# Expert stage of a hybrid block: gelu chunks ahead of the next group's up weights

### Which function is being tuned?

```python
topk_w, topk_idx = jax.lax.top_k(router_probs, K)          # K = 2 of E = 8
topk_w = topk_w / jnp.sum(topk_w, axis=-1, keepdims=True)
for e in range(E):
    h = jax.nn.gelu(flat_x @ w_fc[e], approximate=False)   # 4096 x 256 @ 256 x 1024
    out = out + combine[:, e:e + 1] * (h @ w_proj[e])      # 4096 x 1024 @ 1024 x 256
```

### Which lines change?

On ScalarE `fc_upper` takes a range of halves. The order in a group was: both halves of fc_hi of the next group, gelu 0, pj_hi 1, gelu 1, y of the group before, gelu 2, gelu 3, x_hi, load, pj_hi 0 of the next group. It becomes: pj_hi 1, gelu 0, y, gelu 1, fc_hi 0, gelu 2, fc_hi 1, gelu 3, x_hi, load, pj_hi 0. On VectorE both halves of fc_lo stood ahead of chunk 0; now the first stands behind chunk 1 and the second at the end, behind x_lo. On TensorE the wait for both halves of fc_lo ahead of `up` goes; in the first block the first two matmuls wait for the halves of fc_hi, and the fifth and sixth for those of fc_lo.

```diff
-            def fc_upper(g, par):
+            def fc_upper(g, par, parts=range(DH)):
                 e = expert_of(g)
                 landed = act.value_load(table[0:1, 2, bass.ds(g.at, 1)], min_val=16, max_val=16 * E)
...
-                for a in range(DH):
+                for a in parts:
                     copy(fc_hi[par][:, a, :], w_ffn[:, bass.ds(e, 1), a * DFF:(a + 1) * DFF].rearrange("p a f -> p (a f)"),
                          fc_hi_ready)
...
                 planned(act, g)
-                if after is not None:
-                    fc_upper(after, 1 - par)
+                proj_upper(g, 1)
                 gelu(g, 0)
-                proj_upper(g, 1)
-                gelu(g, 1)
                 if before is not None:
                     outputs(before, 1 - par)
+                gelu(g, 1)
+                if after is not None:
+                    fc_upper(after, 1 - par, range(0, 1))
                 gelu(g, 2)
+                if after is not None:
+                    fc_upper(after, 1 - par, range(1, DH))
                 gelu(g, 3)
...
-            def fc_lower(g, par, e):
-                for a in range(DH):
+            def fc_lower(g, par, e, parts=range(DH)):
+                for a in parts:
...
                 planned(dve, g)
-                if after is not None:
-                    fc_lower(after, 1 - par, expert_of(after))
                 hidden(g, 0)
                 hidden(g, 1)
                 if after is not None:
+                    e = expert_of(after)
+                    fc_lower(after, 1 - par, e, range(0, 1))
                     slot_meta(after)
                 hidden(g, 2)
                 hidden(g, 3)
                 if after is not None:
                     x_lower(after)
+                    fc_lower(after, 1 - par, e, range(1, DH))
...
                 pe.wait_ge(x_lo_ready, g.n + 1)
-                pe.wait_ge(fc_lo_ready, g.n * 2 + 2)
...
                         for hh in range(DH):
+                            if f == 0 and w is fc_hi[par] and n < DH:
+                                pe.wait_ge(fc_hi_ready, g.n * 2 + hh + 1)
+                            if f == 0 and w is fc_lo[par]:
+                                pe.wait_ge(fc_lo_ready, g.n * 2 + hh + 1)
                             ins = mm(hidden_in(g, c)[:, f % 2, :], w[:, hh, f * P:(f + 1) * P], m[:, hh, 0:g.parts * P],
```

### What does the profiler show before the change?

One profiled execution on the slowest core, in us unless ns is written; L12 is line 12 of the kernel. 1 busy time (PEld: TensorE's weight loads), 2 busy tenths in 40 slices (PEclk: granted clock), 3 DMA queues, 4 the chain that ended last, 5 costly groups with the idle time before them and its releaser, 6 DMA issues.

```text
span 735.8 us, 15751 instructions
## 1 busy us (share of the span) xinstructions
PE 641.7 (87%) x4828; PEld 615.7 (84%) x4828; DVE 528.0 (72%) x1249; ACT 403.6 (55%) x696; POOL 429.0 (58%) x333
## 2 busy tenths in 40 slices
PE   0497999999940899998998989999798999899983
PEld 0385888888830899998998989999798999899973
DVE  8764578778767787878777856786876677777771
ACT  1803677667522466574664646566555575647631
POOL 5002226777575366685666665667575567756754
PEclk9997999999975899999999997999998899999997
DMA  9805752222336436431322131213131223222302
GB/s 344 262 0 200 258 173 74 89 96 91 102 110 180 119 100 172 144 54 23 52 44 39 31 56 31 52 23 60 23 52 33 38 45 49 35 45 31 59 8 29
DMA packets 37644, 63.00 MB, mean 86 GB/s; under 512 B 3696, under 2 KB 32944, under 8 KB 36400
## 3 DMA queue, kind: packets, MB, share of 16 engines
q0 software_dynamic: 13296, 18.00, 14.0%
q1 hardware_dynamic: 14816, 34.52, 13.6%
q10 hardware_dynamic: 9440, 9.36, 5.0%
HBM read 36.98 MB, written 24.89 MB: 84 GB/s over the span
## 4 chain that ended last, share of the span: by engine, by line
PE 72%; DVE 12%; issue 6%; ACT 3%; ACTq 2%; POOL 1%; DMA 1%; DVEq 1%; POOLq 0%
PE psP L1575 13%; PE psT L1558 13%; PE psO L1575 12%; PE psV L1558 6%; PE psG L1558 6%; PE psG L1428 4%; PE psV L1438 3%; DVE fc_lo L1273 3%; PE psT L1418 2%; PE psS L1543 2%; PE psT L1447 2%; PE psS L1473 1%; DVE gst L904 1%; PE psS L1471 1%; ACT fc_hi L671 1%
## 5 line engine op out<-in xcount | busy, mean ns | idle before, releaser
L628 POOL TENSOR_TENSOR pj_lo<-w_ffn,pj_hi 128x1024 fp32r<-128x1024 f32 x78 | 199.3, 2555 | 129.6 <-ACT pj_hi L671 118.8
L1273 DVE TENSOR_TENSOR fc_lo<-w_ffn,fc_hi 128x1024 fp32r<-128x1024 f32 x78 | 139.1, 1822 | 91.4 <-ACT fc_hi L671 91.4
L671 ACT ACTIVATE pj_hi<-w_ffn 128x1024 fp32r x78 | 82.5, 1058 | 114.7 <-PE psO L1575 98.3
L618 POOL DMA_INDIRECT out<-y,add_id x71 | 111.0, 1564 | 51.0 <-POOL add_id L611 27.7
L1575 PE MATMUL psP<-pj_hi,h_hi 128*128 128x256 f32 x312 | 95.2, 305 | 18.3 <-DVE h_lo L1273 18.1
L671 ACT ACTIVATE fc_hi<-w_ffn 128x1024 fp32r x78 | 78.3, 1051 | 38.3 <-issue 38.3
L1575 PE MATMUL psP<-pj_lo,h_hi 128*128 128x256 f32 x312 | 91.1, 292 | 0.0
L1575 PE MATMUL psP<-pj_hi,h_lo 128*128 128x256 f32 x312 | 90.7, 291 | 0.0
L1575 PEld LDWEIGHTS psP<-pj_hi,h_hi 128*128 128x128 f32 x312 | 62.9, 202 | 20.0 <-DVE h_lo L1273 16.2
L582 POOL DMA_INDIRECT slots<-rows,slot x64 | 63.6, 993 | 19.1 <-issue 13.4
L1575 PE MATMUL psO<-pj_hi,h_lo 128*128 128x256 f32 x256 | 73.7, 288 | 0.0
(11 more groups left out here) (284 smaller groups left out, 1638.4 us busy)
## 6 DMA issues: line engine op xcount, KB each, us to landing
w_ffn<-in_w_ffn SPq DMA_DIRECT2D x8, 2048.0 KB, 8.2
xg<-slots ACTq DMA_DIRECT2D x31, 265.0 KB, 2.9
xc<-in_x_ch SPq DMA_DIRECT2D x4, 1024.0 KB, 8.4
out<-x SPq DMA_DIRECT2D x16, 256.0 KB
x<-in_x_tok SPq DMA_DIRECT2D x1, 3072.0 KB, 24.5
slots<-fill SPq DMA_DIRECT2D x9, 265.0 KB, 4.5
out<-y,add_id POOLq DMA_INDIRECT x71, 4.0
w_in<-in_w_in SPq DMA_DIRECT2D x1, 1024.0 KB, 13.4
```

The lines of the kernel that those rows point to most:

```text
L618: nc.gpsimd.indirect_dma_start(out_d, bass.IndirectOffsetOnAxis(ap=add_id[par][:, s:s + 1], axis=0), y[par][:, s, :], None, compute_op=ALU ...
L628: nc.gpsimd.tensor_tensor(pj_lo[:, 4 * a:4 * a + 4, :], w_ffn[:, bass.ds(e, 1), (2 + a) * DFF:(3 + a) * DFF].rearrange("p a (c d) -> p (a ...
L671: nc.scalar.activation(out, src, ACT.Copy, **kw).then_inc(done, 1)
L1273: v.tensor_tensor(out, whole, upper.bitcast(F32), ALU.subtract).then_inc(done, 1)
```

### How long did it take before?

| what | us |
|---|---|
| three timed runs | 740.51, 742.47 (median), 743.84 |
| profiled execution, its time | 737.61 |
| profiled execution, span | 735.8 |
| mean granted clock of TensorE, whole span | 0.940 |
| expert stage, from the first up matmul to the end of the last down half | 242.1 to 724.9 |
| PE, DVE, ACT, POOL busy | 641.7, 528.0, 403.6, 429.0 |

### What happened to the run time?

Change in run time: -2.8%.

The changed kernel takes 721.16 us (median of 10 runs, 719.11 to 721.97), the kernel before in the same measurement 741.49 us (10 runs, 738.88 to 743.84). The ratio is 0.9724, with a 95% interval from 0.9702 to 0.9746: faster by 20.3 us. The forecast was 722.0 us. The profiled execution of the changed kernel took 721.59 us (span 719.6).

The account below looks back on a forecast made before the run. TensorE bounds full groups, so time is only around half groups: five pairs fall from 128.70 to 108.25 us, saving 20.45, giving 717.2 us from the profiled 737.61 and 722.0 from the median 742.47; range 712 to 728.

Parts of the forecast that it names:

- Stall and mechanism: Behind half groups, VectorE's two fc_lo delay gelu chunks and TensorE stands 3.43 us; removing this saves 20.45 us in five pairs.
- Full groups at no cost: In full groups VectorE's second fc_lo starts 0.2 us ahead of GpSimd's pj_lo, so a group still costs 11.95 us.
- the first rival: Full groups: table-read step of 1.80 us, not 1.47, puts GpSimd first in eight groups, 13 us lost: 735; chance 0.15.
- The price of a lost port: Full group where GpSimd's pj_lo precedes VectorE's second fc_lo: fc_lo ends at 14.1, TensorE stands 1.6 us, the upper bound.
- The slow rival: GpSimd reaches the port first in the loop's 24 full groups, 39 us lost against 20 won: 761 us; chance 0.14.
- The half group: Half group takes 9.2 us with 0.6 wait, plus 0.5 in the next up half: 9.7, where it now costs 8.64.
- Loop jumps, left as they are: Two pairs behind the loop's jump back stay unchanged; if they get their clock back, at most another 9 us.
- the stall only moves: Up half: the new wait for fc_lo takes all that h_lo gave, 742 us; chance 0.07.
- half groups gain less: Half groups: second fc_hi and last gelu come about 1 us later on ScalarE, half the gain left: 732 us; chance 0.08.

Follow-up runs that it names:

- the two kernels with the late port: Changed kernel with reductions ahead of x_lo where the next group is full, VectorE about 0.95 or 0.22 us later at the port: 768.27 and 727.53 us.
- the kernel with the late port: Changed kernel with two reductions (512 and 256 columns) ahead of x_lo where the next group is full, VectorE about 0.95 us later: 768.27 us.

### Why was the prediction right, and where it missed?

**Stall and mechanism: right.** The group behind a half group runs at full clock without its wait, and the pairs saved 20.34 us where 20.45 were forecast. The experiment with ScalarE's order alone brought the stall to nearly every group by the same order on VectorE: a subtraction at the head of its list, with the gelu chunks behind it. There it waits for its input; in the earlier trace rows it ran long against GpSimd.

**Full groups at no cost: right, in three groups by luck.** In most full groups the step for the table reads was 1.47 and not 1.80: fc_hi 0 at 4.55, fc_lo 0 at 5.75, both as computed. The second fc_lo starts at 10.32 (forecast 10.4), so VectorE leads by 0.31 or more and not by 0.2. But in groups 13, 23 and 33 the long step of the first rival did come. Group 13 (first up matmul at 395.02), ScalarE's gelu 1 and fc_hi 0, then the second fc_lo and pj_lo:

```profile
398.10 0.58 ACT L798 ACTIVATE psT<-psT 128x512 f32<-128x512 f32 x1
399.88 1.06 ACT L671 ACTIVATE fc_hi<-w_ffn 128x1024 fp32r x1 [1.20 <-PE psG L1564]
...
405.65 1.22 DVE L1275 TENSOR_TENSOR fc_lo<-w_ffn,fc_hi 128x1024 fp32r<-128x1024 f32 x1
...
405.73 5.77 POOL L628 TENSOR_TENSOR pj_lo<-w_ffn,pj_hi 128x1024 fp32r<-128x1024 f32 x2 [1.99 <-ACT pj_hi L671]
```

The step is 1.78 us. For it the rival had fc_lo at 10.75, behind pj_lo at 10.63; they came at 10.63 and 10.71. VectorE won by 0.08 us, since its third chunk starts 1.31 us after fc_lo 0 (computed: 1.42) and pj_lo came 0.08 later. The prediction had neither, so that these groups cost nothing was luck. The Trainium skill (SBUF — State Buffer, "Who interferes with whom") says that the order of issue decides who is blocked, and for the whole instruction. The runs agree: 1.21 us became 3.45 where GpSimd was ahead by 0.02 us, and stayed 1.21 where VectorE was ahead by 0.11.

**The price of a lost port: right as a wait, low for the group.** 1.6 us were computed for a group, as the upper bound; the waits in the two kernels with the late port measured 1.44 to 1.83, but TensorE's own work grows beside them (12.21 us in group 8 of the kernel with the late port, for 11.95), so a group behind a lost port takes 1.7 to 2.2 us more. The slow rival was priced at 761, from 24 groups lost on 722; the kernel that loses 24 took 768, with 4.7 of it in the pairs.

**The half group: the sum right, the split off.** Forecast were 9.2 (with a wait of 0.6 for h_lo) and 0.5 in the next up half. Measured were 9.36 and 12.35 - 11.96 = 0.39: one 0.16 more, the other 0.11 less, and that they nearly cancel is luck. TensorE's matmuls stand for h_lo for 0.39 us (9.36 - 8.97), and its weight loads for 0.60. In the up half it is not a matmul that waits but its weight load. The two loads, in groups 11 and 12:

```profile
381.06 0.19 PEld L1581 LDWEIGHTS psP<-pj_hi,h_hi 128*128 128x128 f32 x1 [0.60 <-DVE h_lo L1275]
383.58 0.19 PEld L1564 LDWEIGHTS psT<-x_hi,fc_lo 128*128 128x128 f32 x1 [0.31 <-DVE fc_lo L1275]
```

**Loop jumps, left as they are, and group 0, which the prediction doesn't name: missed for the profiled execution.** Its forecast was 717.2, it took 721.59. The span fell by 16.2 us: 20.34 in the pairs, 0.5 by an earlier start of the stage and 0.4 in groups 17 and 27, less 3.8 in the four groups at the jumps and 1.3 in group 0 (14.76 for 13.47). The second execution of the kernel before has as much without the change: 58.22 for the four, 14.47 for group 0. It has the four by other shares, though: its two half groups take 30.14 us for 28.48 in the changed kernel, and its stops 4.30 for 6.04. Against that one the span falls by 22.6: 21.32 in the pairs, 0.7 by the start, 0.9 in groups 17 and 27, less 0.3 in group 0. So the failing step was to take one execution's jumps and first group as a property of the kernel. The forecast of the median escaped it, since it was made from the median, 4.9 us above that execution; a part of the stops that may come of the change (some 1.2 us for both) is too small to see in the medians.

**Other cases.** That the stall only moves is refuted: the up half behind a half group grows by 0.39 us. That half groups gain less is refuted as well; but behind it lay something that the prediction did not look for: the reads were on the path, and taking them ahead is worth another 5.4 us in the pairs.

### What carries over to other kernels?

In an engine's list, put what somebody waits for now ahead of what is needed a group later, and look at what stands behind each wait. Where two engines share a port, compute who arrives first, and by how much: a few hundredths of a us decide on a fixed price, so aim at a lead of some tenths. Values that an instruction only needs for its address are best read ahead of a wait, not behind it.

### What did the runs show of the hardware that was not expected?

- Two table reads ahead of fc_hi cost 1.2 us on ScalarE (from gelu 1 to fc_hi 0: 1.48 against 0.28), and the profile books this idle time under an engine that had long been done.
- The stop at a jump back of the loop differs between executions of one kernel (1.92 and 1.85, then 2.11 and 2.19 in the kernel before; 3.12 and 2.92, then 2.47 and 2.31 in the changed one). The half group behind it ran at mean clocks of 0.55 to 0.62 and took 13.5 to 15.1 us, the longer time at the lower clock, in every run but that of ScalarE's order alone (0.51 and 0.52, 17.4 and 17.1 us, with a wait in it). The Trainium skill (Runtime: NRT & Kernel Launch, "Instruction fetch mechanics") says that a taken branch out of the fetched pages holds an engine until the target is fetched; no run here shows the cause of the stop.
